# Pairwise field interactions: which stages have their products reduced by ScalarE, and the order of the start

### What is the reference?

```python
B, F, E = 512, 32, 64
e = stack([tbl_f[ids[:, f]] for f in range(F)], axis=1)        # B x F x E, float32
row_idx, col_idx = np.triu_indices(F, k=1)                     # 496 pairs of fields
p, q = e[:, row_idx, :], e[:, col_idx, :]
z = einsum('bpe,fpe,bpf->bp', p, kernel, q)                    # kernel: E x 496 x E
h = concatenate([z, dense_ctx], axis=1)                        # B x 512
h = maximum(h @ W_top1 + b_top1, 0)
h = maximum(h @ W_top2 + b_top2, 0)
y = h @ W_top3                                                 # B x 1
```

### What does the change do?

Quad (0, 1) takes the place of quad (6, 7) in the batch-first tile. Its stages are not gathered, so TensorE turns them back and ScalarE copies them to quads ("back"). Quad (0, 1) has batch blocks in stages 2, 3, 4, 10, 12 and 14, and quad (6, 7) has pairs in stage 8 and folds from 9 on. There are still 32 batch blocks of 124; fold blocks go from 52 to 60 and the blocks summed in twos from 40 to 32. The warm-up matmuls go from 20 to 15, a small copy makes ScalarE's table load happen earlier, and the loads of ident and sel are issued before the byte conversions and not after them.

```diff
-FIRST_HOT_US, HOT_STAGE_US, JOIN_US = 7.9, 5.2, 1.6
+FIRST_HOT_US, HOT_STAGE_US, JOIN_US = 6.5, 5.2, 1.6
-FIRST_WARM, HALF_WARM = 20, 12
+FIRST_WARM, HALF_WARM = 15, 12
-ROW_QUADS = [(4, 5), (6, 7)]
-BATCH_FROM = {(4, 5): 6, (6, 7): 10}
+ROW_QUADS = [(0, 1), (4, 5)]
+BATCH_AT = {(0, 1): (2, 3, 4, 10, 12, 14), (4, 5): tuple(range(6, NJ))}
-WHOLE = [((6, 7), 9)]
+WHOLE = []
-FOLD_QUADS = [q for q in QUADS if q not in ROW_QUADS and q != QUADS[-1]] + [(6, 7)]
+FOLD_QUADS = [q for q in QUADS[:-1] if q != (4, 5)]
...
-                kind = "batch" if BATCH_FROM.get(q, NJ) <= J else "pairs" if whole else "fold"
+                kind = "batch" if J in BATCH_AT.get(q, ()) else "pairs" if whole else "fold"
...
-        if J >= FOLD_FROM:
+        if J >= FOLD_FROM - 1:
...
     for J in HOT_STAGES:
         turn()
+        if J - 1 in ROW_QUADS[0]:
+            steps.append(("back", J - 1))
+            pe += TURN_US
...
+            def back_out(i):
+                act.wait_ge(back_turned, i + 1)
+                act.copy(quads[:, 0, :, i * 2 * E:(i + 1) * 2 * E],
+                         u_ps[i][:, 0, :].rearrange("p (t c) -> p t c", t=TB)).then_inc(back_ready, 1)
...
             for i in range(2):
                 wait_front(act, i)
                 load_table(2 * i)
                 load_table(2 * i + 1)
+                if i == 0:
+                    act.wait_ge(zeros_ready, 1)
+                    act.copy(y_sb[:, 0:1], zeros[:, 0:1])
+            act.dma_start(ident[:, :], ident_d).then_inc(const_in, 16)
+            act.dma_start(sel_sb[:, :], sel).then_inc(const_in, 16)
             for i in range(len(HOT_STAGES)):
                 bytes_of(i)
...
-            act.dma_start(ident[:, :], ident_d).then_inc(const_in, 16)
-            act.dma_start(sel_sb[:, :], sel).then_inc(const_in, 16)
+                if i >= 2:
+                    back_out(i - 2)
...
+                elif what == "back":
+                    if n == 0:
+                        pe.wait_ge(const_in, 2 * 16)
+                    pe.wait_ge(x_ready, n + 1)
+                    for t in range(TB):
+                        last = pe.transpose(u_ps[n][:, 0, t * P:(t + 1) * P], factor[:, n, t * P:(t + 1) * P],
+                                            ident[:, :])
+                    last.then_inc(back_turned, 1)
...
+                        if n < 2:
+                            pe.wait_ge(back_ready, n + 1)
```

More of the change, by code:

```diff
@@ L515, in build @@
         turned = sem("turned")
+        back_turned = sem("back_turned")
+        back_ready = sem("back_ready")
         x_ready = sem("x_ready")
@@ L789, in _ @@
                         i = ROW_QUADS.index(quad_of(m))
+                        if n == 0:
+                            dve.wait_ge(back_ready, 2)
                         by = quads[:, i:i + 1, 2 * half:2 * half + 2, :].rearrange("p q t c -> p q (t c)")
@@ L846, in _ @@
                     else:
-                        d = dma_stages().index(n)
-                        if d == 0:
-                            pe.wait_ge(const_in, 2 * 16)
                         pe.wait_ge(field_in[n], 2 * TB * 16)
```

### What does the profiler show before the change?

How to read it: one execution, slowest core, us unless ns; L and a number is a source line. 1 busy time by engine, 2 the same in 40 slices (tenths; PEclk the granted TensorE clock), 3 DMA queues, 4 the chain that set the end, 5 groups by cost and what they waited for, 6 DMA issues and landing times.

```text
span 213.1 us, 4278 instructions
## 1 busy us (share of the span) xinstructions
PE 206.9 (97%) x1264; PEld 88.5 (42%) x1264; DVE 160.4 (75%) x164; ACT 145.7 (68%) x1057; POOL 118.8 (56%) x126
## 2 busy tenths in 40 slices
PE   7999998999999999999999999999999999999994
PEld 2355543333453535454453444444344333333441
DVE  0697548688888998989999987999899999801000
ACT  0555412101599796999999989999899999921313
POOL 4777877777777777887777787773113231100000
PEclk9999999999999999999999999999999999999999
DMA  5555956145128458399999999999996989600000
GB/s 159 175 168 170 299 119 178 28 94 159 32 42 264 124 134 261 73 193 282 243 272 295 248 285 229 217 233 215 225 200 136 185 173 201 126 0 0 0 0 0
DMA packets 14655, 34.28 MB, mean 161 GB/s; under 512 B 4141, under 2 KB 4401, under 8 KB 14505
## 3 DMA queue, kind: packets, MB, share of 16 engines
q0 software_dynamic: 6816, 16.79, 39.6%
q1 hardware_dynamic: 6152, 15.05, 22.8%
q10 hardware_dynamic: 1664, 2.18, 3.3%
HBM read 16.18 MB, written 0.00 MB: 76 GB/s over the span
## 4 chain that ended last, share of the span: by engine, by line
PE 68%; issue 11%; DVE 9%; DMA 5%; POOL 3%; ACT 2%; ACTq 1%; DVEq 0%
PE u_ps L888 21%; PE z_ps L920 11%; PE u_ps L596 7%; PE u_ps L872 6%; DVE prod L810 5%; DMA gathered<-in_tbl,ids_sb 5%; PE u_ps L843 5%; DVE early L810 3%; PE t_ps L852 3%; PE u_ps L883 3%; PE u_ps L933 2%; PE t_ps L819 2%; PE z_ps L843 2%; PE u_ps L835 2%; PE u_ps L878 2%
## 5 line engine op out<-in xcount | busy, mean ns | idle before, releaser
L739 ACT ACTIVATE early<-early 128x64 f32<-128x64 f32 x512 | 122.4, 246 | 3.8 <-DVE early L810 3.8
L739 ACT ACTIVATION_READ_ACCUMULATOR early<-early 128x1 f32 x512 | 98.2, 192 | 0.0
L889 PE MATMUL u_ps<-factor,k_sb 64*128 64x512 f32 x160 | 79.1, 612 | 0.0
L888 PE MATMUL u_ps<-factor,k_sb 64*128 64x512 f32 x160 | 78.7, 610 | 0.4 <-DVE early L810 0.4
L679 POOL DMA_INDIRECT gathered<-in_tbl,ids_sb x64 | 62.1, 970 | 19.5 <-issue 19.5
L810 DVE TENSOR_TENSOR prod<-u_ps,split 128x1024 f32<-128x1024 f32 x52 | 60.5, 1217 | 3.6 <-PE u_ps L889 2.9
L810 DVE TENSOR_TENSOR prod<-u_ps,factor 128x1024 f32<-128x1024 f32 x40 | 46.4, 1218 | 6.0 <-PE u_ps L889 6.0
L888 PEld LDWEIGHTS u_ps<-factor,k_sb 64*128 64x128 f32 x160 | 26.8, 186 | 44.6 <-issue 42.4
L687 POOL DMA_DIRECT2D prod<-prod x26 | 24.1, 927 | 31.9 <-DVE prod L810 31.4
L679 POOL DMA_INDIRECT quads<-in_tbl,ids_sb x32 | 32.7, 1023 | 12.1 <-issue 9.4
L810 DVE TENSOR_TENSOR early<-u_ps,quads 128x1024 f32<-128x1024 f32 x32 | 37.6, 1217 | 2.2 <-PE u_ps L872 2.2
(11 more groups left out here) (52 smaller groups left out, 133.8 us busy)
## 6 DMA issues: line engine op xcount, KB each, us to landing
prod<-prod POOLq DMA_DIRECT2D x26, 512.0 KB, 5.9
k_sb<-in_kern SPq DMA_DIRECT2D x9, 768.0 KB, 5.7
split<-factor SPq DMA_DIRECT2D x48, 64.0 KB
prod<-in_tbl ACTq DMA_DIRECT2D x8, 224.0 KB
early<-in_hot_ids SPq DMA_DIRECT2D x4, 256.0 KB, 4.4
swapped<-factor SPq DMA_DIRECT2D x8, 128.0 KB, 5.2
gathered<-in_tbl,ids_sb POOLq DMA_INDIRECT x64
w_sb<-in_w SPq DMA_DIRECT2D x1, 1024.0 KB
```

The lines of the kernel that those rows point to most:

```text
L739: last = act.activation(one, one, ACT.Copy, accum_out=batch_z[:, 2 * (w % 2) + t, z:z + 1])
L888: pe.matmul(u[:, 0, :], k[0:E, :], factor[0:E, J, :], start=True, stop=True)
L889: last = pe.matmul(u[:, 1, :], k[E:P, :], factor[E:P, J, :], start=True, stop=True)
```

### How fast was the old version?

| what | value |
|---|---|
| time, median of 3 | 215.51 us (215.41 to 215.52) |
| profiled execution | 214.88 us, span 213.1 us |
| PE busy | 206.9 us (97%), granted clock 1.00 throughout |
| DVE busy | 160.4 us (75%) |
| ACT busy | 145.7 us (68%) |
| POOL busy | 118.8 us (56%) |
| sums, L920 | 264 matmuls (33 sums of 8), 33.7 us busy |
| blocks' products, L810 | 52 fold, 40 pairs, 32 batch, about 1.22 us each |
| chain that ended last | PE 68%, issue 11%, DVE 9%, DMA 5%, POOL 3%, ACT 2% |

### What was expected?

TensorE was taken to bound the start and early stages, with VectorE as full later. Terms 0.4 - 1.2 + 2.8 - 0.5 - 0.2 = 1.3 us gained: 215.5 - 1.3 = 214.2 us, range 212.8 to 216.0 us.

### Faster or slower?

The kernel now needs 2.2% more time.

| | before | after |
|---|---|---|
| time, median of 6 runs | 215.45 us (214.72 to 215.52) | 220.18 us (218.78 to 222.97) |
| ratio | | 1.0219, interval 1.0181 to 1.0257 |
| profiled execution | 214.88 us, span 213.1 us | 219.91 us, span 218.1 us |

What follows compares the result with a forecast made beforehand.

Steps and rivals of the forecast that it cites:

- rival: From 114 to 126 us, four added folds on full DMA engines: TensorE waits about 3 us more, 217 us; chance slower 0.18.
- 0.2 us for copies that wait behind reductions: Six batch blocks now early: ScalarE's copies of turned stages may wait behind part of a reduction, 0.2 us lost.
- Three sums fewer in the early stages give 2.8 us: Stages 2, 3 and 4, where only TensorE is full: three sums of 0.93 us each fall away, 2.8 us gained.
- The start gains 0.4 us, the turns back cost 1.2 us: Start: table load leaves first conversion's path, about 0.4 us gained; two turns back between hot stages, 0.60 us each, 1.2 lost.
- One sum more later, half hidden: 0.5 us: Later stages, VectorE full: one sum more net (fold sums 13 to 15, rest 33 to 31), about half shows, 0.5 us lost.

### Why was the prediction wrong?

The forecast was 214.2 us, faster, within 212.8 to 216.0 us; measured were 220.18 us against 215.45 us, slower.

- **The main cause, and the term that was missing.** The forecast added up what sums, turns and copies cost. Its sum had no term for a transfer that lands later than the block that needs it; only its rival had one. Two such transfers made the loss: a fold, told here, and a swapped load, told below. A round is the four fold blocks that one sum serves, and their products lie in a ring of seven slots. The product of block 71 needs the slot of an earlier round, so that round must be folded and summed first. One batch unit (two blocks) fewer in stage 11 makes this round complete at block 59, no longer at block 57. Its last fold is issued at 110.9 us and no longer at 107.0 us, and TensorE stands at the sum 11.5 us after the issue, before 12.3 us. The fold takes 13.1 us to land, and TensorE waits 1.65 us. Beside it, on DMA engines whose share is already 1.0 or more, SyncE loads the last layers' weights, 1.5 MB. With that load alone moved to 45 us, where the DMA share was 0.24, the fold landed in 10.4 us, the wait was gone, and the changed kernel took 216.91 us: 3.3 of the 4.7 us by the medians, of which the traces show 2.2 us at this place. The burst stood at 107 us before the change too, and TensorE stood idle for no fold; those of blocks 59 and 61, issued at 109.3 and 111.6 us, took 12.7 and 13.0 us. So the slow landing is old and the order of blocks is new. No run has the old order of blocks back by itself, so this half of the account is read from the plan and the two traces and isn't shown by a run.

- **What else was lost there.** VectorE stands still for 2.0 us at block 71, and for 2.7 us at block 76, where it stood for 1.8 us before; TensorE waits 1.17 us for the gathers of stage 13, before 0.30 us. And 1.2 us are lost at block 68: the plan now has the turn of stage 12 directly ahead of the first block that reads it, and no longer eight blocks earlier, and TensorE waits 0.86 us for ScalarE's copy. The forecast had 0.2 us for copies that wait behind reductions, and this copy began 0.2 us after its turn. What it missed is the place of the turn: the copy itself, 0.57 us, used to pass while TensorE worked on other blocks. Moving the load of weights left the step at block 68 as it was, and no run tried it by itself.

- **"Three sums fewer in the early stages give 2.8 us".** The mechanism was right, the term was oversized and then taken back. With the first swapped load (a DMA that copies features of two fields to the other half of the partitions) in its old place the first products gained 2.0 us between blocks 0 and 28. VectorE needs 1.13 us a block there; a sum fewer only shortens the gaps behind each burst of blocks. And 1.6 us of it went into a load that the diff doesn't name. The edge of the first weight chunk fell from block 4 to block 3, the swapped load of stage 3 slid behind the next chunk, and TensorE waited 1.9 us for it. With that load alone put back the kernel took 218.61 us; with both loads put right 215.67 us against 215.46 us before.

- **"The start gains 0.4 us, the turns back cost 1.2 us".** Together 0.8 us lost; measured 1.68 us at the first block. The turns back were nearly right: each took 0.59 us and made the hot matmuls behind it 0.12 us longer (1.85 against 1.73 us), 1.42 us together. The gain at the start didn't come: the first matmuls on the low bytes of the tables began at 10.19 us, before at 9.93 us. The table load did leave the path (3.17 us), and the issues of ident and sel came onto it (8.12 to 8.97 us), as forecast. What was missed stands ahead of them: the loads that wait for the twelfth warm-up matmul were issued at 6.44 us and before at 5.79 us, as more of the warm-ups ran at the slow pace of 0.43 us. This part of the start varies from execution to execution: in the profiles of the changed kernel and its six variants the first product came 0.8 to 2.8 us later than before. Whether five warm-ups fewer make it vary more wasn't tried. The warm-ups stand 0.43 or 0.22 us apart, but for the first pair (0.40 us) and the one across the change of pace (0.38 us, before 0.36 us). The Trainium skill, "TensorE: Matmul & The Clock Gate", part 1 on the clock gate, says that the clock has two states only, half or full; the two paces agree.

- **"One sum more later, half hidden: 0.5 us".** Of the figures given for it, 33 to 31 are all the sums together; those of blocks summed in twos fell from 20 to 16. The difference of one sum is right all the same. No run takes this term apart: the product of block 28 was 1.39 us late and that of block 66 was 1.50 us late, with up to 2.25 and down to 0.99 us between.

- **The rival.** It held that four added folds on full DMA engines make TensorE wait about 3 us more, and the time 217 us. It named the right place (114 to 126 us), and the waits for a transfer there, with the wrong agent at least in the main: before the change, without the added folds, two folds there took 12.7 and 13.0 us, and after it three took 13.1 to 14.5 us. With quad (6, 7) summed in twos in stages 10 and 11, 28 folds and not 30, the kernel took 221.87 us, slower still, as the sum behind such a fold stood five blocks earlier; the fold landed 10.0 us after its issue at most and not 13.1 us, with the load of weights still beside it. So the folds have a part in the slow landing that no run separates from the order. GpSimd's 4.16 us standstill, the most striking gap in the profile after, wasn't the cause either: with the folds three lookups later the kernel took 219.03 us, and the 4.1 us between blocks 66 and 76 stayed.

The Trainium skill, "DMA: Bandwidth & Descriptors", section "Issuing engines are not separate DMA queues", says that DMAs of all issuing engines end up on the same 16 engines and interleave. The runs agree: a load issued by SyncE, moved away, shortened GpSimd's folds from 11.0 to 9.8 us in the median of the six issued between 100 and 118 us.

### What carries over to other kernels?

When a change regroups work that shares a ring of buffers, write down for each reuse who must be done first, when its transfer is issued and what else is on the DMA engines then; a count of instructions saved says nothing of it. Look through derived quantities (chunk edges, issue orders) for what the diff moves without naming it. A transfer that isn't urgent, such as the last layers' weights, belongs where the DMA share is low: before the change TensorE stood idle for no fold beside this burst, and after it moving the burst gave back 3.3 us.

### What did the runs show that wasn't expected?

- A lookup issued 5 us earlier landed only 2.3 us earlier (stage 13's last: 119.4 to 130.8 us, against 114.4 to 128.5 us) where the DMA share was 1.0 or more.
- A wait can cost more than itself. With 28 folds and not 30, behind the wait of 3.44 us, the granted clock averaged 0.66 for 5 us, a mix of the levels 1.2 and 2.4 GHz, after TensorE had been busy 1.97 of 5 us. The kernel with fewer folds, folds later and the swapped load early had a mean clock of 0.99 in all four executions and took 222.23 us. The changed kernel's spread may come from this in part, which isn't shown: at a mean clock of 1.00 it took 218.78, 219.91 and 220.25 us, at 0.992 220.10, 221.07 and 222.97 us.
- A turn that the plan moved to stand directly ahead of its first reader cost 1.2 us at block 68 in the changed kernel and in each of the four variants that kept the number of folds, whatever loads were moved; no run changed its place.
